# Fused decoder layer: own tokens' sums in five levels of one slot each, with three smaller moves of work

### What is the reference?

```python
# x: (4, 256, 256), all float32
x = x + ssm(layernorm(x))        # z, xs, B, C, dt = x @ W_in; causal conv of 4 taps and silu on xs, B, C
#   y[i,h] = sum_{j<=i} (C_i.B_j) * exp(cum_i - cum_j)[h] * dt_j[h] * xs_j[h] + D[h] * xs_i[h]
#   out    = rmsnorm(y * silu(z)) * norm_w @ W_out
x = x + experts(layernorm(x))    # 4 experts, picked by token id
x = x + retention(layernorm(x))  # u = silu(2-tap conv(x)); q = silu(u@Wq), k = u@Wk, v = u@Wv, g = u@Wg
#   per head of 16: logits = v @ router_w (2 routes); pick = argmax; qk only where picks are equal;
#   o = (tril(q k^T) * weights) @ v; out = (silu(g) * normalised(o)) @ Wout
```

### Which lines change?

The own sums have five levels of one slot each (4 slots and the pairs: 5 masked products where there were 7). Every level is scaled by decay alone, GpSimd adds all five to the diagonal term, and VectorE multiplies the sum by z once, in two halves. The levels' products move: level 0 goes ahead of the projection of unit 8, level 1 ahead of the turning of units 6 and 7, levels 2 and 3 behind it. At the start, the first projection of sequence 1 goes ahead of the turning of sequence 2. In the last stage the gap is projected from `w_gap`, the product of W_v and the router, made on TensorE where 4 of 9 warming products stood and copied by ScalarE; the order of projections is gap, k, q, v. The second half of the lag sums is added up on VectorE, and TensorE then takes one product instead of four. W_v is also loaded by rows, 256 KB more; cb_m has 5 masks where it had 7.

```diff
-LEVELS = [(32, 8), (8, 2), (2, 1)]
+LEVELS = [(32, 16), (16, 8), (8, 4), (4, 2), (2, 1)]
 NL = len(LEVELS)
-SLOTS = [(lv, i) for lv in range(NL - 1) for i in range(1, 4)]
+SLOTS = [(lv, i) for lv in range(NL - 1) for i in range(1, LEVELS[lv][0] // LEVELS[lv][1])]
 NS = len(SLOTS)
 SLOTS_OF = [[s for s, (lv, _) in enumerate(SLOTS) if lv == level] for level in range(NL - 1)] + [[NS]]
 SEAM = NL
 NDECAY = NS + NL + 1
+EX_BANK = 512 // H
...
-WARM_START, WARM_GATE, WARM_NORM, WARM_TURN, WARM_SCALE, WARM_ROUTE, WARM_HEADS = 12, (2, 1), 2, 2, 9, 2, (2, 2)
+WARM_START, WARM_GATE, WARM_NORM, WARM_TURN, WARM_SCALE, WARM_ROUTE, WARM_HEADS = 12, (2, 1), 2, 2, 5, 2, (2, 2)
...
-        LEVEL_BANKS = (1, 5, 1)
+        LEVEL_BANKS = (1, 3, 2, 5, 5)
+        LEVEL_ORDER = (0, 4, 1, 2, 3)
...
             first_channels(0, 0)
             first_channels(1, 0)
-            transpose_h(2)
             pe.wait_ge(hT_sb, 2)
             first_channels(0, 1)
+            transpose_h(2)
             transpose_h(3)
             first_channels(1, 1)
...
                 if lv == 0:
+                    pe.wait_ge(ex_sb, 1)
+                if lv == 1:
+                    pe.wait_ge(cb_past_sb, 1 + C)
+                if lv == 2:
+                    pe.wait_ge(past_taps[HALO], 8)
+                if lv == 3:
                     pe.wait_ge(term_ready, 1)
-                if lv == 1:
+                if lv == 4:
...
-                if lv == 2:
-                    pe.wait_ge(ex_sb, 2)
...
             past_products()
+            level(0)
             past_channels(8)
             past_by_token(4)
-            level(2)
+            level(4)
             past_products_by_token()
             past_channels(9)
+            level(1)
             past_by_token(6)
             past_by_token(7)
-            level(0)
+            level(2)
+            level(3)
             past_by_token(8)
-            level(1)
             past_by_token(9)
-            pe.wait_ge(term_ready, 2)
-            pe.wait_ge(cb_past_sb, 1 + C)
+            pe.wait_ge(term_ready, 4)
             seam(past_units(len(UNITS)) - 1, SEAM_BANKS[0], 0, MZ - 1)
...
+            pe.wait_ge(in_last, 80)
+            pe.wait_ge(route_ready, 1)
+            pe.wait_ge(x1_mean_ready, 1)
+            for kd in range(KD):
+                for vd in range(KD):
+                    mm = pe.matmul(PS[:, W_GAP_BANK, kd * P:(kd + 1) * P], v_by_row[:, vd, kd * P:(kd + 1) * P], route_m[:, vd, :],
+                                   start=(vd == 0), stop=(vd == KD - 1))
+            mm.then_inc(w_gap_ps, 1)
             keep_warm(WARM_SCALE)
...
-            pe.wait_ge(in_last, 64)
+            pe.wait_ge(w_gap_ready, 1)
+            project3(PS[:, GAP_BANK, 0:P], lambda kd: w_gap[:, kd, :], first=True).then_inc(gap_ps, 1)
+            project3(PS[:, K_BANK, 0:P], lambda kd: w_qk[:, kd, DK:2 * DK]).then_inc(k_ps, 1)
+            project3(PS[:, Q_BANK, 0:P], lambda kd: w_qk[:, kd, 0:DK]).then_inc(q_ps, 1)
             for n in range(KD):
-                mm = project3(PS[:, V_BANK, n * P:(n + 1) * P], lambda kd: w_v[:, kd, n * P:(n + 1) * P], first=(n == 0))
+                mm = project3(PS[:, V_BANK, n * P:(n + 1) * P], lambda kd: w_v[:, kd, n * P:(n + 1) * P])
             mm.then_inc(v_ps, 1)
-            project3(PS[:, K_BANK, 0:P], lambda kd: w_qk[:, kd, DK:2 * DK]).then_inc(k_ps, 1)
-            pe.wait_ge(route_ready, 1)
-            pe.wait_ge(v_sb, 1)
-            for kd in range(KD):
-                mm = pe.matmul(PS[:, GAP_BANK, 0:P], route_m[:, kd, :], pairs(v[:, kd, :, :], 0).rearrange("p n t -> p (n t)"),
-                               start=(kd == 0), stop=(kd == KD - 1))
-            mm.then_inc(gap_ps, 1)
-            project3(PS[:, Q_BANK, 0:P], lambda kd: w_qk[:, kd, 0:DK]).then_inc(q_ps, 1)
...
-            for kd in range(KD):
-                pe.wait_ge(weighed, kd + 1)
-                for lag in range(B):
-                    mm = pe.matmul(PS[:, O_BANKS[kd], lag * OWN:P], route_m[:, KD, :],
-                                   pairs(pv[:, kd, :, :], lag).rearrange("p n t -> p (n t)"),
-                                   start=(lag == 0), stop=(lag == B - 1))
-                mm.then_inc(o_ps, 1)
-            pe.wait_ge(eps_ready, 1)
-            for kd in range(KD):
+            pe.wait_ge(weighed, 1)
+            for lag in range(B):
+                mm = pe.matmul(PS[:, O_BANKS[0], lag * OWN:P], route_m[:, KD, :],
+                               pairs(pv[:, 0, :, :], lag).rearrange("p n t -> p (n t)"), start=(lag == 0), stop=(lag == B - 1))
+            mm.then_inc(o_ps, 1)
...
+            pe.wait_ge(lag_sums, B - 1)
+            pe.matmul(PS[:, O_BANKS[1], 0:P], route_m[:, KD, :], pairs(pv[:, 1, :, :], 0).rearrange("p n t -> p (n t)"),
+                      start=True, stop=True).then_inc(o_ps, 1)
...
             first_tap_of_first(1, 0)
+            first_tap_of_first(0, 1)
             turned(2)
-            first_tap_of_first(0, 1)
             turned(3)
...
+            act.wait_ge(w_gap_ps, 1)
+            act.activation(w_gap[:, :, :], PS[:, W_GAP_BANK, 0:KD * P].rearrange("p (k j) -> p k j", k=KD), ACT.Copy)\
+               .then_inc(w_gap_ready, 1)
...
-            act.wait_ge(v_ps, 1)
-            lay_out_values(0)
             act.wait_ge(k_ps, 1)
             act.activation(k[:, :], PS[:, K_BANK, 0:P], ACT.Copy).then_inc(k_sb, 1)
             act.wait_ge(route, 1)
             act.activation(gap[:, :], PS[:, GAP_BANK, 0:P], ACT.Abs).then_inc(gap_ready, 1)
             act.wait_ge(q_ps, 1)
             act.activation(pairs(q, 0).rearrange("p n t -> p (n t)"), PS[:, Q_BANK, 0:P], ACT.Silu).then_inc(q_sb, 1)
-            for lag in range(1, B):
+            act.wait_ge(v_ps, 1)
+            for lag in range(B):
...
-            gate(level_scale[:, 0, :], 0)
-            gate(level_scale[:, 1, :], 1)
             gate(seam_scale[:, :], SEAM)
+
+            def add_term(i, lv):
+                pool.wait_ge(own_sum, i)
+                pool.wait_ge(term_ready, i)
+                pool.tensor_tensor(own_term[:, :], own_term[:, :], terms[:, lv, :], ALU.add).then_inc(own_sum, 1)
+
+            add_term(1, NL - 1)
+            add_term(2, 0)
...
-            pool.wait_ge(own_sum, 1)
-            pool.wait_ge(term_ready, 1)
-            pool.tensor_tensor(own_term[:, :], own_term[:, :], terms[:, NL - 1, :], ALU.add).then_inc(own_sum, 1)
-            pool.wait_ge(own_sum, 2)
-            pool.tensor_tensor(y_own[:, :], own_term[:, :], z[:, :], ALU.mult).then_inc(own_sum, 1)
-            for lv in range(NL - 1):
-                pool.wait_ge(own_sum, lv + 3)
-                pool.wait_ge(term_ready, lv + 2)
-                pool.tensor_tensor(y_own[:, :], y_own[:, :], terms[:, lv, :], ALU.add).then_inc(own_sum, 1)
+            for lv in range(1, NL - 1):
+                add_term(lv + 2, lv)
...
-            def gated_level(lv):
-
-                dve.wait_ge(scale_ready, lv + 1)
-                dve.wait_ge(level_ps, lv + 2)
-                dve.tensor_tensor(terms[:, lv, :], PS[:, LEVEL_BANKS[lv], :], level_scale[:, lv, :], ALU.mult)\
-                   .then_inc(term_ready, 1)
+            def decayed_level(lv):
+
+                dve.wait_ge(ex_sb, 2)
+                dve.wait_ge(level_ps, LEVEL_ORDER.index(lv) + 1)
+                dve.tensor_tensor(heads(terms[:, lv, :]), heads(PS[:, LEVEL_BANKS[lv], :]), over_head(ex_own[:, lv, :]),
+                                  ALU.mult).then_inc(term_ready, 1)
...
-            unit_conv(6)
-
-
-            dve.wait_ge(in_own, 32)
+            dve.wait_ge(in_lead, 16)
             dve.wait_ge(diag_sum, 1)
             dve.scalar_tensor_tensor(coef[:, :], dt_own[:, 0, :], cbd[:, :], d_skip[:, :], ALU.mult, ALU.add)\
                .then_inc(coef_ready, 1)
+            unit_conv(6)
             unit_tap(7, 2)
             weigh_past(4)
             unit_tap(8, 1)
             unit_tap(7, 3)
-            dve.wait_ge(ex_sb, 2)
-            dve.wait_ge(level_ps, 1)
-            dve.tensor_tensor(heads(terms[:, NL - 1, :]), heads(PS[:, LEVEL_BANKS[NL - 1], :]), over_head(ex_own[:, NL - 1, :]),
-                              ALU.mult).then_inc(term_ready, 1)
+            decayed_level(4)
+            decayed_level(0)
             weigh_past(6)
             unit_conv(8)
             weigh_past(7)
+            decayed_level(1)
             unit_tap(9, 2)
             unit_tap(9, 3)
-            gated_level(0)
+            decayed_level(2)
+            decayed_level(3)
             weigh_past(8)
-            gated_level(1)
             weigh_past(9)
...
-            dve.wait_ge(scale_ready, NL)
+            dve.wait_ge(own_sum, NL + 1)
+            for part in (slice(0, 2 * P), slice(2 * P, 4 * P)):
+                dve.tensor_tensor(y_own[:, part], own_term[:, part], z[:, part], ALU.mult).then_inc(y_own_ready, 1)
+            dve.wait_ge(scale_ready, 1)
             dve.wait_ge(seam_ps, 1)
```

(56 more changed lines are left out.)

### What did one profiled run look like?

The page is one execution under the profiler, slowest core; times in us unless marked ns, Lnnn a source line. Parts: engine busy times, 40 slices in busy tenths (PEclk is TensorE's granted clock), DMA queues, the critical chain, the costliest instruction groups (busy, mean ns, idle before and its releaser), DMA issues.

```text
span 79.4 us, 1452 instructions; the slowest of 8 cores (78.7 to 79.4 us)
## 1 busy us (share of the span) xinstructions
PE 73.2 (92%) x518; PEld 54.2 (68%) x518; DVE 52.7 (66%) x140; ACT 41.1 (52%) x107; POOL 31.1 (39%) x53
## 2 busy tenths in 40 slices
PE   4999959999999999889999999998999999999960
PEld 4999839478455466525563444687998989877850
DVE  0166799889999984999989956617275340446440
ACT  5024378274659989752678890433211123567610
POOL 3000111106738849999998986023000030031000
PEclk9999999999999999999999999999999999999999
DMA  0989999989868751000000000000000000000002
GB/s 18 270 106 269 294 286 294 311 241 240 241 201 239 164 214 46 0 0 0 0 0 0 0 0 0 12 0 0 0 0 0 0 0 0 8 0 0 0 0 66
DMA packets 3991, 6.99 MB, mean 88 GB/s; under 512 B 400, under 2 KB 2192, under 8 KB 3856
## 3 DMA queue, kind: packets, MB, share of 16 engines
q1 hardware_dynamic: 3840, 6.83, 31.3%
q10 hardware_dynamic: 144, 0.07, 0.3%
HBM read 6.77 MB, written 0.13 MB: 87 GB/s over the span
## 4 chain that ended last, share of the span: by engine, by line
PE 64%; DVE 12%; DMA 9%; ACT 6%; issue 2%; SPq 2%; DVEq 0%
PE PS L387 10%; DMA x_all<-in_x_past 9%; DVE xc L1039 5%; PE PS L571 5%; PE PS L363 5%; PE PS L577 4%; PE PS L478 4%; PE PS L373 4%; PE PS L595 3%; PE PS L629 2%; PE PS L494 2%; PE PS L551 2%; PE PS L335 2%; PE PS L446 2%; SPq L284 2%
## 5 line engine op out<-in xcount | busy, mean ns | idle before, releaser
L1039 DVE SCALAR_TENSOR_TENSOR xc<-PS,lead_sb,xc 128x446 f32<-128x446 f32 (+2 forms) x24 | 15.0, 672 | 1.5 <-ACT xc L655 1.4
L363 PE MATMUL PS<-ones 128*128 128x128 f32 x80 | 13.1, 318 | 1.1 <-DVE ones L975 1.1
L363 PEld LDWEIGHTS PS<-ones 128*128 128x128 f32 x80 | 12.3, 231 | 1.5 <-DVE ones L975 1.1
L387 PE MATMUL PS<-hT,w_x 128*128 128x448 f32 x24 | 10.3, 552 | 0.0
L713 ACT ACTIVATE xc<-xc 128x448 f32<-128x448 f32 x10 | 5.6, 572 | 3.4 <-DVE xc L1039 3.4
L926 POOL TENSOR_TENSOR src<-xsd,ex_slot 128x512 f32<-128x512 f32 x6 | 6.3, 1091 | 0.0
L494 PEld LDWEIGHTS PS<-ident_sb,xc 128*128 128x128 f32 (+1 forms) x32 | 3.6, 133 | 3.8 <-issue 2.0
L387 PEld LDWEIGHTS PS<-hT,w_x 128*128 128x128 f32 x24 | 4.1, 190 | 2.8 <-issue 2.6
L1076 DVE TENSOR_TENSOR past_src<-PS,w_past 128x512 f32<-128x512 f32 x8 | 5.4, 682 | 0.3 <-PE PS L494 0.3
L874 POOL COPY hT_own<-hT 128x64 f32<-128x64 f32 x4 | 1.0, 258 | 11.5 <-ACT hT L667 11.5
L655 ACT ACTIVATE xc<-PS,lead_sb 128x448 f32<-128x448 f32 x8 | 5.0, 625 | 1.0 <-PE PS L387 1.0
(11 more groups left out here) (189 smaller groups left out, 151.2 us busy)
## 6 DMA issues: line engine op xcount, KB each, us to landing
x_all<-in_x_past SPq DMA_DIRECT2D x4, 256.0 KB, 4.3
experts_w<-in_ctxT SPq DMA_DIRECT2D x1, 1024.0 KB, 15.9
w_z<-in_w_z SPq DMA_DIRECT2D x1, 512.0 KB, 10.9
w_out_sb<-in_w_out SPq DMA_DIRECT2D x1, 512.0 KB, 13.4
cb_m<-in_cb_masks SPq DMA_DIRECT2D x1, 448.0 KB, 9.7
w_x<-in_w SPq DMA_DIRECT2D x1, 384.0 KB, 6.4
lead_sb<-in_lead SPq DMA_DIRECT2D x1, 305.0 KB, 6.2
w_qk<-in_w_qk SPq DMA_DIRECT2D x1, 256.0 KB, 10.1
```

Source lines behind the costliest of these rows:

```text
L363: pe.matmul(PS[:, bank, 0:P], ones[:, :], ones[:, :], start=True, stop=True)
L387: mm = pe.matmul(unit_psum(n), w_tile(m, kd), hT[:, kd, 2 * pair:2 * pair + 2, 0:PAST], start=(kd == 0), stop=(kd == KD - 1))
L1039: dve.scalar_tensor_tensor(mine[:, :, tap:], unit_psum(n)[:, :, 0:PAST - tap], conv_w[:, m, HALO - tap:TAPS - tap], mine[:, :, tap:], ALU. ...
```

### What were the times without the change?

| | |
|---|---|
| time, median of 3 | 81.22 us |
| profiled execution | 81.12 us |
| its span, slowest core | 79.4 us |
| PE busy | 73.2 us (92%), 518 instructions |
| DVE busy | 52.7 us (66%) |
| ACT busy | 41.1 us (52%) |
| POOL busy | 31.1 us (39%) |

### What happened to the run time?

The edit cost 3.3% of the run time.

The changed kernel takes 83.89 us (median of 4, 83.66 to 84.14) against 81.22 for the kernel before on the same chip: a ratio of 1.0327, 95% interval 1.0300 to 1.0355, so 2.7 us slower. The forecast was 81.8 us with a range up to 82.5.

The account below looks back on a forecast made before the run. TensorE was taken to bound the start and last stage, with the middle's chain passing between TensorE, VectorE (nearly always busy) and ScalarE. Sum: -0.55 + 2.0 - 0.8 = +0.65, so 81.8 us, range 80.4 to 82.5.

Parts of the forecast that it names:

- 2.0 for the own sums: Middle: the first half of yz comes about 2.0 us later, 1.5 with the start's gain; counted as +2.0 us.
- 1.35 for the other parts: Start and last stage: counted as -0.55 us and -0.8 us.
- Direction: Whole kernel: +0.65 us; chances 0.52 slower, 0.12 within 0.3%, 0.36 faster by over 0.3%.
- The start: Start: one projection of 0.76 us leaves the chain, ScalarE still turns the last sequence later; -0.55 us, carried to the middle.
- The last stage: Last stage: projections end about 0.45 us earlier, shorter lag sums give 0.3 to 0.5 more; counted as -0.8 us.
- TensorE's order: Middle: levels 0 and 1 ahead of turning units 6 and 7; weighing unit 6 starts about 1.7 us later in its own frame.
- GpSimd's tail: Middle's end: two adds of 1.28 us in a row after level 2's scaling, then VectorE's product with z, 0.65 us.
- The step that failed: Middle: two fewer masked products save TensorE 1.8 us, VectorE loses its wait of 0.97 us; no clock change was counted.
- The strongest way to the other side: Middle: VectorE's waits absorb the shuffle, yz no later in its own frame; 79.9 us; chance of faster by over 0.3%: 0.36.

### Why was the prediction wrong?

The main cause of the slowdown is the new arrangement of the own sums. With the own sums put back in three levels, and the start and the last stage as changed, the kernel took 80.01 us (0.989 of the kernel before, timed beside it); with all of the change it took 1.0327 of it. So the own sums cost about 3.5 us, and the other parts gave 0.9 back. The forecast had 2.0 for the own sums and 1.35 for the other parts.

**Direction: right.** Slower was forecast, by 0.65 us (which from 81.22 gives 81.9, where 81.8 was written); it was 2.7, above the range's end of 82.5.

**The start, forecast -0.55 us: right in kind, too large.** The projection of sequence 1 did leave the chain, but the step sizes start 0.33 us earlier, not 0.55. The chain now goes through the last sequence's normalisation and turning instead, which had been just behind.

**The last stage, forecast -0.8 us: near in size, by one of its two steps.** From the experts' end to the kernel's end it is 16.0 us where it was 16.7. The gap projected without waiting for v was to give 0.45 and gave 0.6. Adding up half of the lag sums on VectorE was to give 0.3 to 0.5 and gave nothing: from VectorE's products with v to the last projection it is 4.09 us where it was 4.08, as the chain now goes through the short adds on VectorE. Making the gap's weights in place of products that nobody reads cost nothing, as forecast.

**TensorE's order, forecast about 1.2 us later at the weighing of unit 6 with the start's gain counted: right, a little small.** It starts at 42.41 where it had been 41.02, and waits 0.82 us for TensorE. With levels 0 and 1 put back behind the turning of units 6 and 7 (and level 0's scaling behind the weighing of unit 7), and products that nobody reads keeping the clock up in both kernels, the ratio falls from 1.0189 to 1.0110, 0.6 us.

**GpSimd's tail, forecast as two adds in a row and then the product with z: the mechanism was right.** With products that nobody reads put into TensorE's waits, the chain ends in two adds of 1.28 us and the product with z, and the first half of yz (the own and past sums, gated by z) starts at 51.94 against 49.98: 1.96 later where 1.5 was forecast. With the clock kept up, and levels 0 and 1 behind the turning of units 6 and 7, leaving two of GpSimd's adds out takes off 1.0 us (1.0110 to 0.9988). The Trainium skill, GPSIMD Engine Reference, section "Elementwise — side-by-side cycle accounting", has an elementwise add of 2048 fp32 elements take 1.96 times as long on GpSimd as on VectorE. Here, at 128x512, GpSimd's add takes 1.28 us and VectorE's scaling, a product, takes 0.68: 1.9 times, so the trace is near that ratio.

**The step that failed: the clock, which the sum did not have.** The forecast counted that VectorE loses its waits and TensorE needs 1.8 us less, and took the seam and all behind it at their old durations. But work that goes from a full TensorE to a full VectorE leaves TensorE waiting. The source of the last turning came 1.98 us later from ScalarE (47.39 against 45.41): 1.39 from the later weighing of unit 6, and 0.6 from level 1's scaling, now ahead of that source on VectorE. And the 2.74 us of masked products that had stood between the last two turnings now stood ahead of both. So TensorE waited 1.09 and 1.87 us ahead of the last two turnings, where it had waited 0.18 and nothing, the granted clock fell from 1.00 to 0.50 (2.4 to 1.2 GHz), and the seam took 3.64 us where it took 1.94. With eleven products that nobody reads put into those waits, the clock stayed at 1.00 and the kernel took 82.36 us, 1.0189 of the kernel before: the lost clock is 1.1 us (give or take 0.3) of the 2.7. The changed kernel itself says the same: in two of its four executions one core kept the clock, with spans of 81.0 and 80.6 us, where the slowest core took 82.4 and 82.0. By the Trainium skill, TensorE: Matmul & The Clock Gate, section "What's actually happening", the slow state is the default and activity releases it; the trace agrees in that the clock fell behind TensorE's waits and stayed when they were filled.

**The clock is not the whole miss.** The time came out 2.0 us further up than forecast. Of this 1.1 is the clock, about 0.45 is what the start and the last stage gave less than the 1.35 counted, and the other 0.45 lies in the own sums with the clock kept up, 2.4 us where 2.0 was forecast. At 1.0189 the kernel would still take 82.8 us where the kernel before takes 81.22.

**What the clock hides.** It isn't simply added to the rest. While the seam runs slowly, GpSimd's adds and the product with z run beside it: leaving two adds out of the changed kernel left it at 1.0355, no faster, but took 1.0 us off where the clock was kept up. The 3.5 us of the own sums are therefore, taken off one after the other: 1.1 for the clock, 0.6 for TensorE's order, 1.0 for the two adds, and 0.8 that is left between 0.9988 and 0.989. The shares hang on the order of taking off: with the order put back first, it gives 1.5 (1.0327 to 1.0143), and filling the wait that is left gives only 0.3 more (to 1.0110). The last 0.8 was not isolated; in the trace of the kernel with the two adds left out, the chain goes through VectorE's scalings of four levels, each 0.6 to 0.7 us, ahead of the last weighings. That the two more scalings are its cause is likely but not shown.

**The strongest way to the other side, 79.9 us, did not come about:** it had yz no later than before, and yz came 2.77 us later. The start and the last stage alone, with the own sums as they were, give 0.989, that is 80.3 from 81.22.

### What carries over to other kernels?

When a change takes work from the engine whose clock depends on its activity and gives it to a full one, look for the waits that this opens in the first, and price everything behind them at half clock too; a few products that nobody reads in those waits show in one run whether that is the cost. Here the independent work that filled such a wait before had been moved ahead of it. Count the passes of the last engines in the chain (here one add of 1.28 us per level, one after the other) before counting what finer levels save in products. Where two costs lie side by side, taking away the shorter one shows nothing, and taking away the longer one shows only what it stands above the other; take both away before you price either.

### What did the runs show of the hardware?

- The granted clock fell from 1.00 to 0.50 though no single wait of TensorE ahead of it was over 1.87 us; in the 4 us in which it waited (44 to 48) it had been busy for 1.15 us (0.91 and 0.24).
- At the lower level four turnings of 128x128 took 1.08 us where they took 0.63, and the seam 3.64 us where it took 1.94.
- In one execution, with equal waits of 1.87 us, two cores kept the clock and six lost it (mean clock 1.000 in cores 6 and 7, 0.953 to 0.979 in the others). In the kernel with levels 0 and 1 put back behind the turning of units 6 and 7, with one wait of 1.94 to 1.96 us in every core, three cores lost it and five kept it.
- Cores that lost it regained it at different times: in the changed kernel core 2 was at 1.00 by 52 us, core 4 only after 54.
